# The rotary part of a cross attention: who multiplies, copies and rotates, and through which PSUM banks

## The diff under test

Both head groups of a sequence are now one 64-row projection: four products per half (two sequences, queries and keys) go to the four quarters of the array. They are written to a pair of the score banks, which of the two changes with the step, and no longer to bank 7. ScalarE copies the projection out of PSUM with the bias, GpSimd multiplies by the tables, adds, copies to 16 bits and subtracts; DVE has no part in it. In a step there is one projection, at its end, in place of two. The steps are written out on every engine instead of looped, and several of TensorE's and DVE's pieces change places.

```diff
-        attqk = sb("attqk", [P, 2, HG, 2, 64])
+        attqk = sb("attqk", [P, 2, 2, 64])
...
+        def turned_pair(j, n):
+            return (8 * j + min(j, NT - 3) + n) % 2
+
+        def rotary_pair(j):
+            return 1 if j < 3 else turned_pair(j - 3, 8)
...
@@ gpsimd
-            pool.wait_ge(in_att, 64)
-            pool.wait_ge(xq_tok, HALVES)
-            for qk in range(2):
...
-                pool.tensor_tensor(bct[:, qk], bct[:, qk], xmw[:, qk], ALU.add).then_inc(bias_ok, 1)
...
-                pool.tensor_tensor(rot[qk], tqk[qk][:, 0], tqk[qk][:, 1], ALU.add).then_inc(qk_add[qk], 1)
-                pool.wait_ge(qk_add[qk], 2 * j + 1)
-                pool.tensor_tensor(rot[qk], rot[qk], bct[:, qk], ALU.add).then_inc(qk_add[qk], 1)
+            def rotate(n, j):
+                pool.wait_ge(qk_read, 2 * j + 2)
+                pool.tensor_tensor(tqk[:, n], tqk[:, n], ropet[:], ALU.mult).then_inc(qk_add[n], 1)
+                pool.wait_ge(qk_add[n], 2 * j + 1)
+                if j:
+                    pool.wait_ge(qk_lo[n], j)
+                pool.tensor_tensor(rot[n], tqk[:, n, 0], tqk[:, n, 1], ALU.add).then_inc(qk_add[n], 1)
+
+            def split(n, j):
+                slot = j % 2
+                pool.wait_ge(qk_add[n], 2 * j + 2)
...
+                pool.tensor_scalar(qkp[slot][:, 0, n], rot[n], 1.0, 0.0, ALU.mult, ALU.add).then_inc(qk_hi[n], 1)
+                pool.wait_ge(qk_hi[n], j + 1)
+                pool.tensor_tensor(qkp[slot][:, 1, n], rot[n], qkp[slot][:, 0, n], ALU.subtract).then_inc(qk_lo[n], 1)
...
+            for j in range(2, NT):
+                rotate(1, j)
+                split(1, j)
+                if j + 1 < NT:
+                    power(j + 1)
+                rotate(0, j)
+                split(0, j)
@@ scalar
-                act.activation(qkp[slot][:, 0, qk], rot[qk], ACT.Copy).then_inc(qk_hi[qk], 1)
+            def rotary(j):
+                act.wait_ge(qk_full, j + 1)
+                if j:
+                    for n in range(2):
+                        act.wait_ge(qk_add[n], 2 * j)
+                p = 2 + 2 * rotary_pair(j)
+                for r in range(2):
+                    act.activation(tqk[:, :, r], ps[:, p:p + 2, r * D:(r + 1) * D], ACT.Identity,
+                                   bias=attb[:, r:r + 1]).then_inc(qk_read, 1)
...
                 exps(j, 3, 1)
+                exps(j, 3, 0)
                 if last > 3:
-                    high(1, i, c + 3)
-                exps(j, 3, 0)
+                    rotary(j + 3)
 
             step(0, 0)
-            with act.Fori(0, 2) as i:
+            for i in range(2):
@@ vector
-                dve.tensor_tensor(tqk[qk], ps[:, bank, :].rearrange("p (a t) -> p a t", a=2), ropet[:],
-                                  ALU.mult).then_inc(qk_read[qk], 1)
@@ tensor
-            def project_qk(qk, i, c):
+            def project_qk(i, c):
                 j, slot = 2 * i + c, c % 2
-                first = isinstance(j, int) and j < 2
-                if not first:
-                    take(qk_read[qk], j + 1)
-                elif j == 0:
+                if j < 1:
                     pe.wait_ge(bcl_ok, NT)
+                elif j < 3:
+                    pe.wait_ge(qk_read, 2 * j)
                 else:
-                    pe.wait_ge(qk_read[qk], j)
-                bank = 4 + qk if first else 7
+                    pe.wait_ge(e_ok, 8 * (j - 3) + 7)
+                p = 2 + 2 * rotary_pair(j)
...
                 for r in range(2):
-                    for k, src in enumerate((x1n, ctxt[slot])):
-                        last = pe.matmul(ps[64 * k:64 * k + 64, bank, r * D:(r + 1) * D], attqk[:, k, qk, r], src,
-                                         start=True, stop=True)
-                last.then_inc(qk_full[qk], 1)
+                    for n in (1, 0):
+                        seq = slice(64 * n, 64 * n + 64)
+                        for k, src in enumerate((x1n, ctxt[slot])):
+                            last = pe.matmul(ps[64 * k:64 * k + 64, p + n, r * D:(r + 1) * D], attqk[seq, k, r],
+                                             src[seq], start=True, stop=True)
+                last.then_inc(qk_full, 1)
...
+                turned(i, c, 3, 0, last > 1)
+                weigh(i, c, 2, 1)
+                if last > 3:
+                    project_qk(i, c + 3)
                 divide(j, 0)
```

More of the change, by code:

```diff
@@ L60 @@
 WV, WO = range(2)
-BV, BO = 4, 5
+BV, BO = 2, 3
 W_IN, W_DT, W_X, W_OUT = 0, 1024, 3072, 7168
@@ L94, in decoder @@
         w8l = sb("w8l", [P, NHID, D], FP8)
-        attqk = sb("attqk", [P, 2, HG, 2, 64])
+        attqk = sb("attqk", [P, 2, 2, 64])
         attw = sb("attw", [P, 2, P])
-        attb = sb("attb", [P, 6])
+        attb = sb("attb", [P, 4])
         ropet = sb("ropet", [P, 2, D])
-        bct = sb("bct", [P, 2, D])
         bo2 = sb("bo2", [P, 1])
@@ L164, in decoder @@
         vst = [dtt[:, 2 * i:2 * i + 2].rearrange("p b (k h d) -> p b k h d", k=2, h=HEADS) for i in range(2)]
-        tqk = [taps[:, i].rearrange("p a t -> p (a t)").rearrange("p (a t) -> p a t", a=2) for i in range(2)]
+        tqk = taps[:, 0:2].rearrange("p n a t -> p n (a t)").rearrange("p n (r t) -> p n r t", r=2)
         rot = [taps[:, 2, 2 * i:2 * i + 2].rearrange("p a t -> p (a t)") for i in range(2)]
@@ L256, in decoder @@
         zo_ok = sem("zo_ok")
-        bias_ok = sem("bias_ok")
         bo_full = sem("bo_full")
@@ L265, in decoder @@
         x1n_ok = sem("x1n_ok")
[L266 to L270, removed]
+        qk_full, qk_read = sem("qk_full"), sem("qk_read")
+        qk_add = [sem("qk_add0"), sem("qk_add1")]
+        qk_hi = [sem("qk_hi0"), sem("qk_hi1")]
+        qk_lo = [sem("qk_lo0"), sem("qk_lo1")]
         v_full, v_read = sem("v_full"), sem("v_read")
@@ L358, in context @@
                 if not (isinstance(j, int) and j < 2):
-                    sp.wait_ge(qk_full[0], j - 1)
+                    sp.wait_ge(qk_full, j - 1)
                 sp.dma_start(ctxt[slot], X[:, bass.ds(j, 1), :].rearrange("p a d -> p (a d)")).then_inc(
@@ L395, in _ @@
             step(0, 0)
-            with sp.Fori(0, 2) as i:
+            for i in range(2):
                 step(i, 1)
@@ L494, in low @@
[L494 to L498, removed]
-                    for b in range(2):
-                        pool.wait_ge(st_in[slot][b], 16 * 4 * k)
-                        pool.wait_ge(k_in[slot][b], 16 * 3 * k)
-                pool.tensor_tensor(qkp[slot][:, 1, qk], rot[qk], qkp[slot][:, 0, qk], ALU.subtract).then_inc(qk_lo[qk], 1)
@@ L504, in _ @@
-            pool.wait_ge(bias_ok, 6)
-            for j in range(2):
[L506 to L512, removed]
+            def rotate(n, j):
[5 more added lines that the diff above has]
+                pool.tensor_tensor(rot[n], tqk[:, n, 0], tqk[:, n, 1], ALU.add).then_inc(qk_add[n], 1)
@@ new lines, in split @@
+            def split(n, j):
+                slot = j % 2
+                pool.wait_ge(qk_add[n], 2 * j + 2)
+                if j > 1:
+                    for b in range(2):
+                        pool.wait_ge(st_in[slot][b], 16 * 4 * (j // 2))
+                        pool.wait_ge(k_in[slot][b], 16 * 3 * (j // 2))
+                pool.tensor_scalar(qkp[slot][:, 0, n], rot[n], 1.0, 0.0, ALU.mult, ALU.add).then_inc(qk_hi[n], 1)
+                pool.wait_ge(qk_hi[n], j + 1)
+                pool.tensor_tensor(qkp[slot][:, 1, n], rot[n], qkp[slot][:, 0, n], ALU.subtract).then_inc(qk_lo[n], 1)
@@ L514, in _ @@
+            pool.wait_ge(in_att, 64)
+            for j in range(2):
+                power(j + 1)
+                for n in (1, 0):
+                    rotate(n, j)
+                    split(n, j)
             pool.wait_ge(z_ok, CT * HALVES)
@@ L760, in _ @@
             rounded_z(2)
-            high(1, 0, 0)
+            rotary(0)
             integers_z(2)
-            high(0, 0, 0)
             silu(3)
@@ L791, in exps @@
                     act.wait_ge(pv_ok, 4 * j + u - 3)
-                act.activation(pt[2 * u + q], ps[:, 2 + 2 * q:4 + 2 * q, :], ACT.Exp).then_inc(e_ok, 1)
+                p = 2 + 2 * turned_pair(j, 2 * u + 1 - q)
+                act.activation(pt[2 * u + q], ps[:, p:p + 2, :], ACT.Exp).then_inc(e_ok, 1)
             def weighted(j, b):
@@ L804, in back @@
                 act.activation(attT, ps[:, 7, 0:D], ACT.Copy).then_inc(at_read, 1)
-            high(1, 0, 1)
-            high(0, 0, 1)
+            rotary(1)
             maxima(0, 0, 0)
-            high(1, 0, 2)
+            rotary(2)
             def step(i, c, last=9):
@@ L814, in step @@
                 exps(j, 0, 1)
-                if last > 2:
-                    high(0, i, c + 2)
                 values(i, c)
@@ L823, in step @@
                 exps(j, 1, 0)
-                exps(j, 2, 1)
                 if not first:
                     back(j - 1)
+                exps(j, 2, 1)
                 exps(j, 2, 0)
@@ L1094, in normalise @@
```

(128 more changed lines are left out.)

2 lines of the change are left out of this document (removed).

## The program it belongs to

```python
x = x + _L0_attn_ref(_layernorm(x), ...)              # recurrent mixer
x = x + _L0_xattn_ref(_layernorm(x), ctx_2048, ...)   # cross attention
x = x + _L0_ffn_ref(_layernorm(x), ...)               # feed-forward

# cross attention: b=16, ch=64, t=256, h=8 heads of kc=8, d_rope=4
q = _proj(Wq, bq, x)          # einsum('oc,bct->bot') + b
k = _proj(Wk, bk, c)
v = _proj(Wv, bv, c)
q = _rope(q, 4); k = _rope(k, 4)   # x*cos + neg_half*sin on 4 of 8 channels
p = softmax(q @ k.T / sqrt(8))
out = _proj(Wo, bo, p @ v)
```

## The kernel as it stood

| what | value |
|---|---|
| time, median of 3 runs (lowest, highest) | 308.36 us (308.3, 308.81) |
| profiled execution, its own time | 311.31 us |
| its span | 309.4 us |
| PE busy | 237.0 us (77%) |
| DVE busy | 242.4 us (78%) |
| ACT busy | 193.2 us (62%) |
| POOL busy | 92.3 us (30%) |
| 120 to 135 us: PE, DVE, ACT busy, granted clock | 8.36, 14.66, 8.94 of 15.00 us, 0.98 |
| 150 to 170 us: PE, DVE, ACT busy, granted clock | 18.10, 14.30, 8.96 of 20.00 us, 0.62 |
| 190 to 210 us: PE, DVE, ACT busy, granted clock | 18.14, 16.45, 13.88 of 20.00 us, 1.00 |

### Profiler output for the unedited kernel

One profiled execution on the slowest core, in us unless ns is written; L12 is line 12 of the kernel. 1 busy time (PEld: TensorE's weight loads), 2 busy tenths in 40 slices (PEclk: granted clock), 3 DMA queues, 4 the chain that ended last, 5 costly groups with the idle time before them and its releaser, 6 DMA issues. The chain is left out here.

```text
span 309.4 us, 6208 instructions
## 1 busy us (share of the span) xinstructions
PE 237.0 (77%) x2090; PEld 127.0 (41%) x2090; DVE 242.4 (78%) x486; ACT 193.2 (62%) x291; POOL 92.3 (30%) x140
## 2 busy tenths in 40 slices
PE   0196188894868938735889898989898999987994
PEld 0152145443536524421333333333333443436994
DVE  4859977988698999968777787879787888735653
ACT  2559045557898979370155676767676878883562
POOL 6963993000050003435231423323231800101000
PEclk9999759997697999967558999999999999999999
DMA  7950000056005000011101111111111110000111
GB/s 229 387 174 1 0 1 2 1 179 228 0 3 188 0 0 2 17 38 38 48 2 40 50 45 46 41 31 51 31 48 33 38 41 26 3 0 2 36 51 53
DMA packets 14895, 17.06 MB, mean 55 GB/s; under 512 B 2568, under 2 KB 12824, under 8 KB 14872
## 3 DMA queue, kind: packets, MB, share of 16 engines
q1 hardware_dynamic: 14872, 16.75, 16.7%
HBM read 10.30 MB, written 1.05 MB: 37 GB/s over the span
## 5 line engine op out<-in xcount | busy, mean ns | idle before, releaser
L1198 DVE TENSOR_REDUCE mx<-ps 128x2 f16<-128x512 f32 x128 | 81.7, 686 | 5.6 <-PE ps L1631 3.4
L1631 PE MATMUL ps<-xpp 32*128 32x256 f16 x256 | 42.9, 293 | 7.9 <-DVE mx L1198 6.9
L792 ACT ACTIVATE xc<-ps 128x1024 f32<-128x1024 f32 x32 | 32.2, 1015 | 24.0 <-PE ps L1652 23.8
L1383 PE MATMUL ps<-W,xq 128*128 128x512 bf16 x96 | 25.7, 414 | 2.3 <-DVE W L952 1.4
L1652 PE MATMUL ps<-xpp 32*128 32x256 f16 x256 | 27.0, 281 | 0.0
L490 POOL TENSOR_TENSOR taps<-taps 128x256 f32<-128x256 f32 x16 | 11.6, 726 | 41.4 <-DVE taps L1103 41.4
L1631 PEld LDWEIGHTS ps<-xpp 32*128 32x128 f16 x256 | 12.2, 94 | 23.4 <-DVE mx L1198 20.9
L1669 PE MATMUL ps<-xc,dtt 128*32 128x256 f32 x256 | 21.0, 399 | 0.8 <-ACT cc L798 0.6
L502 POOL TENSOR_TENSOR xpp<-taps,xpp 128x256 f16<-128x256 f32 x16 | 11.6, 728 | 32.7 <-ACT xpp L684 32.7
L1509 PE MATMUL ps<-xmw,attqk 128*64 128x256 f32 x64 | 19.7, 439 | 1.7 <-DVE xmw L1096 1.7
L1509 PE MATMUL ps<-taps,attqk 128*64 128x256 f32 x64 | 19.7, 439 | 0.0
(11 more groups left out here) (176 smaller groups left out, 568.8 us busy)
## 6 DMA issues: line engine op xcount, KB each, us to landing
xpp<-xpp SPq DMA_DIRECT2D x96, 32.0 KB, 1.9
W<-w_x SPq DMA_DIRECT2D x1, 2048.0 KB, 12.5
W<-w_gate SPq DMA_DIRECT2D x1, 2048.0 KB, 7.5
X<-x_in SPq DMA_DIRECT2D x2, 512.0 KB, 4.7
W<-w_dt SPq DMA_DIRECT2D x1, 1024.0 KB, 8.0
W<-w_lin SPq DMA_DIRECT2D x1, 1024.0 KB, 10.0
X<-ctx_in SPq DMA_DIRECT2D x1, 1024.0 KB, 5.6
taps<-X SPq DMA_DIRECT2D x8, 128.0 KB, 2.0
```

Source lines behind the costliest of these rows:

```text
L792: act.activation(pt[2 * u + q], ps[:, 2 + 2 * q:4 + 2 * q, :], ACT.Exp).then_inc(e_ok, 1)
L1198: dve.tensor_reduce(mx[b][:, hg, :, 2 * pair + e], ps[:, e, :].rearrange("p (q k) -> p q k", q=2), AX, ALU.max, negate=True).then_inc(s_re ...
L1383: last = pe.matmul(ps[:, bank + i, :], xq[:, g // 2, k, t * P:(t + 1) * P], w3(first, k, n, slice(c0, c0 + INNER)), start=k == 0, stop=k = ...
L1631: yield pe.matmul(ps[:, g % 2, q * D:(q + 1) * D], qst[slot][head, b, hg, q * P:(q + 1) * P], kst[slot][head, b, hg, :], start=True, stop= ...
```

## On the chip

Faster: a run takes 3.6% less time than it did.

The kernel takes 297.38 us (median of four runs, 296.96 to 299.8) where the one before took 308.33 us (308.22 to 308.81): a ratio of 0.9641, 95% interval 0.96 to 0.9682, so 10.95 us faster. The profiled execution after took 297.73 us, near its median; that of before took 311.31 us, about 3 us above its own, so the two spans (309.4 and 295.9 us) differ by more than the kernels do. Part of that was there before the changed work: GpSimd's second power instruction begins at 116.37 us before and at 114.14 us after, and at 113.85 us in a later run of the old kernel with a change only further on.

What follows compares the result with a forecast made beforehand. TensorE, busy about nine tenths of a 16.4 us step and working in order, was taken to set the pace. 308.4 - 9 - 1.5 + 1.5 = 299.4, rounded to 299.5 us, range 295 to 305.

Steps and rivals of the forecast that it cites:

- One projection in place of two: At each step's end on TensorE: 64-row weights in four array quarters leave one projection of two, 1.0 us a step.
- The 0.80 us in which TensorE waited for bank 7: Idle after the second projection, before the divide, while DVE's rope product reads bank 7; goes with the score pairs.
- DVE has room: In the steady steps DVE isn't the limit; losing 0.69 us twice per step counts only ahead of them, perhaps 1.5 us.
- the two predicted terms: In TensorE's steps: 1.0 us from one projection fewer and 0.80 us of bank 7 idle, sum 1.8 us, 9 us in five.
- GpSimd's longer chain: 7 us for two sequences plus 0.55 us power; key loads some 8.3 us into a step, next step 14.8 us, barely hidden.
- the way to a slower kernel: GpSimd's passes stretch by half to 10.6 us, SyncE's order holds steps to 18.4 us, 318 us; slower 0.12.
- a gain of 1.5 us and a loss of 1.5 us: Ahead of the steps: full DVE gains perhaps 1.5 us on two tiles; first steps may lose 1.5 us through GpSimd's chain.
- the main terms: In five projecting steps: shorter projection, 1.0 us, and no bank 7 idle, 0.80 us, sum 1.8 us a step, 9 us.

## Looking back

### Why the prediction was right

The kernel went from 308.33 to 297.38 us because each of the five attention steps that project queries and keys became shorter in TensorE's own order of work: 82.82 us for them before, 71.79 us after, 11.03 us in all. A step at full clock fell from 16.38 to 14.00 us. The prediction's picture of it holds: TensorE, busy for 14.88 us of a step before and for 13.51 us after, sets the pace, and a shorter projection and the end of a wait on a PSUM bank shorten the step. Three kernels that stand between the two split the 2.38 us:

| from, to | what differs | step, us | gain |
|---|---|---|---|
| before, to before with steps written out | the hardware loop | 16.38 to 15.81 | 0.57 |
| to the same with the product on ScalarE and GpSimd | DVE's 1.38 us a step | 15.81 to 15.46 | 0.35 |
| to after with 128-row weights | score banks for bank 7, one projection place, order, the cast on GpSimd | 15.46 to 14.82 | 0.64 |
| to after | 64-row weights | 14.82 to 14.00 | 0.82 |

In each of the three the four steps agree within 0.02 us. The split holds for this order of the parts; in another it is a different one, as the fourth point says.

- One projection in place of two was predicted to give 1.0 us a step. Right in mechanism and size: TensorE's time in projections fell by 1.07 us a step (8.67 to 4.38 us in four steps). With 128-row weights put back alone, the projection took 1.88 us instead of 1.02 us and the step 14.82 us instead of 14.00 us; another 0.22 us (8.67 to 7.79 us in four steps) came in the row above it, where two projections became one piece.
- The 0.80 us in which TensorE waited for bank 7 was predicted to go. It is gone after, and it stayed, as 0.70 us behind ScalarE, where the product left DVE but bank 7 was kept. In the table's third row TensorE's idle time falls by 0.42 us a step, not by 0.70 us, as some shorter gaps grow. Banks, order and the cast's move to GpSimd weren't taken apart. The Trainium skill, "TensorEngine Tiling (Array Packing)", section Gotcha 1: PSUM Pressure, says that row tiles write to different banks, which is why a projection in row halves takes a pair of banks; no run here had both halves in one bank.
- Missing from the sum: the loop, 0.57 us a step. The prediction doesn't speak of it, yet with nothing changed but the steps written out the old kernel took 306.2 us where it took 309.45 us beside it. On DVE, the statistics with an address from a register were followed by 0.24 to 0.25 us idle, and the maxima came at least 0.21 us later after the division than in written-out steps (0.44 us behind the loop's turn). With DVE's steps alone written out a step took 16.00 us, so DVE has two thirds of it.
- Also missing: DVE's relief inside a step. It was said that DVE has room, and its freed time was counted only ahead of the steps. In the old kernel, moving the product to ScalarE and GpSimd gave 0.35 us a step for DVE's 1.38 us. In the changed kernel, with DVE's product put back alone, the steps at full clock took 15.16 and 15.51 us instead of 14.00 us: there the same product is worth about 1 us or more, as TensorE waits 0.33 us for DVE to leave the score bank and 0.78 us for maxima. So "DVE has room" was the weak step of the prediction.
- Of the 2.38 us a step, the two predicted terms gave 1.46 us by the table, and 1.87 us as read in TensorE's own rows (1.07 us of projection, 0.80 us of waiting), where 1.8 us was predicted. Either way about 0.5 us a step or more came from what the sum left out, the loop and DVE's relief. In the four steps at full clock that made 9.53 us in place of 7.2 us; the first step, part of which ran at the lower clock, gained 1.50 us. Together they are the 11.03 us where 9 us was predicted.
- GpSimd's longer chain was predicted to put the key loads 8.3 us into a step and to be barely hidden. (Its own terms, 8.3 us, 4.3 us of issues and 2 us to land, sum to 14.6 us and not to the 14.8 us that it gives.) GpSimd takes 7.13 us, the loads begin at 191.71 us, 8.0 us into the step, the next step's first product comes 13.95 us into it, and in steps 1 to 4 the view of waits puts 0.9 us of TensorE's weight-load waits in all, 0.3 us at most, down to these loads. In the steps GpSimd's passes didn't stretch (1.27 us for each product; the very first, ahead of the steps, took 1.78 us), so the way to a slower kernel didn't come about.
- Ahead of the steps a gain of 1.5 us and a loss of 1.5 us were set against each other. From GpSimd's second power instruction to the first value product it is 41.27 us before and 40.67 us after, 0.6 us gained in traces where the clock varies. The loss is seen, and it is larger: before step 0 TensorE waits 3.75 us for a load of the row maxima, which SyncE issues behind all the keys and queries. What made up for it wasn't taken apart, so that the two cancel is luck. In the timeline after (TensorE, then SyncE):

```profile
154.16 0.39 PE L1615 MATMUL ps<-xpp 32*128 32x256 f16 x2 [3.75 <-DMA xpp<-xpp]
```

```profile
143.93 1.75 SPq L342 DMA_DIRECT2D xpp<-xpp  x3
...
152.46 0.52 SPq L356 DMA_DIRECT2D xpp<-xpp  x1
```

The outcome, 297.38 us, lies 2.1 us under the predicted 299.5 us: the main terms were right, and the two that were left out both worked in the same direction.

### What to carry to other kernels

Where one engine works its queue in order and is nearly always busy, count the waits of that queue and the length of its pieces. Another engine's busy time counts only as far as it ends such a wait, and that depends on where its piece stands: DVE's product of 1.38 us was worth 0.35 us a step in the old order and about 1 us or more in the new one. A loop over steps can have a price in every step that the busy shares don't show, here 0.57 us; look for short idle times behind instructions on the engine that feeds the critical one. Undoing parts of a change doesn't add up when a clock falls as well: 128-row weights cost 0.82 us a step, DVE's product 1.16 us in its shortest step, and both together 3.68 us, of which 1.66 us is TensorE's longer busy time at the lower clock.

### What was not expected of the hardware

TensorE's granted clock fell inside dense steps in two kernels. In the changed kernel with both 128-row weights and DVE's product, the windows show 0.91 and 0.83, and a step was 3.68 us longer than after, where the two costs alone sum to 1.98 us. In the changed kernel with DVE's product alone, in the longest of its four executions, TensorE had waited 0.33, 0.78 and 0.21 us within 2 us, and 1.3 us behind the last of them the weighing of 0.64 us took 1.08 us, the length that it has at a granted clock of 0.50, the lower level of 1.2 GHz; the same waits one step later were followed by no fall. In these two kernels TensorE was idle for 1.72 and 1.65 us of a step, against 1.50 us before and 0.48 us after, where the clock stayed at 1.00 from 170 to 250 us; no single wait there was longer than 0.8 us, and the waits of 0.8 and 0.2 us before stood 2 us or more apart. The Trainium skill, "TensorE: Matmul & The Clock Gate", section What's actually happening, says that the default state is throttled and activity releases it; these traces agree in that the falls came in the two kernels in which TensorE was idle longest. That the waits are the cause is argued, not shown by a run of its own.
